# Expert rows turned by DMA moves and VectorE block transposes in place of TensorE transposes

**Trace summary.** The page is one execution under the profiler, slowest core; times in us unless marked ns, Lnnn a source line. Parts: engine busy times, 40 slices in busy tenths (PEclk is TensorE's granted clock), DMA queues, the critical chain, the costliest instruction groups (busy, mean ns, idle before and its releaser), DMA issues. The chain is left out here.

```text
span 1697.4 us, 34485 instructions
## 1 busy us (share of the span) xinstructions
PE 1643.4 (97%) x10879; PEld 1328.2 (78%) x10879; DVE 1069.8 (63%) x1892; ACT 751.6 (44%) x1364; POOL 749.9 (44%) x848
## 2 busy tenths in 40 slices
PE   9998999999999998999999999899999999999997
PEld 8886787888777776777777777678888888888876
DVE  6554566565566656977978987755464646436654
ACT  4334344344434425666655765524342424224542
POOL 3101433333333315898888866442451515215451
PEclk9999999999999997999999998999999999999999
DMA  8657666676676759887677775347655546346784
GB/s 250 212 213 216 184 194 171 192 202 194 178 202 194 180 160 184 195 189 179 164 166 183 167 167 181 103 114 249 200 161 160 179 139 212 105 147 204 232 261 108
DMA packets 192257, 309.52 MB, mean 182 GB/s; under 512 B 22248, under 2 KB 143800, under 8 KB 184192
## 3 DMA queue, kind: packets, MB, share of 16 engines
q1 hardware_dynamic: 172624, 227.16, 48.1%
q0 software_dynamic: 14768, 46.27, 11.2%
q10 hardware_dynamic: 4752, 34.61, 5.4%
HBM read 224.30 MB, written 83.66 MB: 181 GB/s over the span
## 5 line engine op out<-in xcount | busy, mean ns | idle before, releaser
L2190 ACT ACTIVATE a_prob<-a_st_bank 125x448 f32<-125x448 f32 x384 | 189.9, 544 | 150.0 <-PE a_st_bank L2012 142.6
L2302 DVE TENSOR_REDUCE part_max<-a_s_bank 112x1 f32<-112x500 f32 (+1 forms) x368 | 225.1, 670 | 38.5 <-PE a_s_bank L1989 27.7
L3045 DVE TENSOR_TENSOR e_u_sb<-o_or_u_bank,e_b_row 128x512 f32<-128x512 f32 x134 | 92.4, 689 | 224.5 <-PE o_or_u_bank L2782 222.9
L2780 PE MATMUL o_or_u_bank<-e_w_hi,e_xT_hi 128*128 128x512 f32 x520 | 207.3, 399 | 0.9 <-DVE e_w_lo L3038 0.4
L2782 PE MATMUL o_or_u_bank<-e_w_hi,e_xT_lo 128*128 128x512 f32 x520 | 204.4, 393 | 0.0
L2781 PE MATMUL o_or_u_bank<-e_w_lo,e_xT_hi 128*128 128x512 f32 x520 | 203.9, 392 | 0.0
L2862 ACT ACTIVATE e_g_hi<-e_g_bank 128x256 fp32r<-128x256 f32 x133 | 51.1, 384 | 341.1 <-PE e_g_bank L2789 341.1
L2962 POOL DMA_INDIRECT out<-l_rows,e_y_row x33 | 53.2, 1613 | 285.2 <-DVE l_rows L3088 144.9
L1830 POOL TENSOR_TENSOR a_part_sum<-a_prob 125x448 f32<-125x448 f32 x128 | 146.3, 1148 | 20.7 <-ACT a_prob L2190 20.4
L1047 POOL TENSOR_TENSOR m_prob_sum<-m_prob 112x224 f32<-112x224 f32 x128 | 93.7, 737 | 136.6 <-ACT m_prob L1289 128.5
L2938 POOL TENSOR_TENSOR e_w_lo<-e_w_raw,e_w_hi 128x1024 fp32r<-128x1024 f32 x28 | 102.5, 3671 | 49.0 <-ACT e_w_hi L2872 49.0
(11 more groups left out here) (449 smaller groups left out, 4308.3 us busy)
## 6 DMA issues: line engine op xcount, KB each, us to landing
e_w_raw<-L_ffn_Wl SPq DMA_DIRECT2D x96, 512.0 KB, 8.1
e_b_row<-L_ffn_bl ACTq DMA_DIRECT2D x33, 1024.0 KB, 5.3
m_c_in<-ctx POOLq DMA_DIRECT2D x12, 1000.0 KB, 6.2
v<-m_cv SPq DMA_DIRECT2D x48, 224.0 KB
a_v_sb<-v SPq DMA_DIRECT2D x32, 336.0 KB
m_q_st<-q SPq DMA_DIRECT2D x93, 112.0 KB, 3.1
m_k_st<-k SPq DMA_DIRECT2D x93, 112.0 KB, 3.1
first<-k SPq DMA_DIRECT2D x24, 375.0 KB, 5.5
```

The costliest lines, as they stand in the source:

```text
L2190: act.activation(prob[s % 2][:, hh, 2 * u:2 * u + 2, :], st_bank[n % SB][0:CR, 0:2 * S].rearrange("p (e q) -> p e q", e=2), ACT.Exp).then_ ...
L2302: dve.tensor_reduce(out, scores, AX.X, ALU.max).then_inc(s_free, 1)
L2780: pe.matmul(out, xT_hi[:, slot, k, :], w_h, start=(k == 0), stop=False)
```

**Starting point.**

| | before |
|---|---|
| median time, us | 1697.34 (1697.21 to 1701.4) |
| span of the profiled execution, us | 1697.4 |
| TensorE busy, whole span | 1643.4 us, 97% |
| VectorE busy | 1069.8 us, 63% |
| ScalarE busy | 751.6 us, 44% |
| GpSimd busy | 749.9 us, 44% |
| TensorE busy from 1300 to 1400 us | 99.91 us |
| VectorE busy in the same stretch | 50.63 us |
| ScalarE busy in the same stretch | 35.28 us |

**Task.**

```python
h_NM2H = jnp.einsum('md,ndh->nmh', x_MD, Wl1) + bl1[:, None, :]
a_NMH, b_NMH = (h_NM2H[..., :H], h_NM2H[..., H:])
y_NMD = jnp.einsum('nmh,nhd->nmd', jax.nn.silu(a_NMH) * b_NMH, Wl2) + bl2[:, None, :]
...
y_MD = jnp.einsum('mn,nmd->md', ew_MN, y_NMD)
```

**Patch.** The feature that stands in partition p of block k is now feature 4p + k, where it was 128k + p. The rows of the first expert weight are laid out on the host to match, and the two sets of rows that TensorE still turns (those of steps 0 and 1) are read with a stride of four. From step 2 on the rows take another way. At the end of the last quarter of step st ScalarE issues 16 DMAs, each of which moves a block of 32 partitions x 128 floats of the rows of step st + 2 from `x_in` to another partition group of `x_moved_sb`. At the start of the first quarter of step st + 1 VectorE waits for all 16 and transposes the tile in blocks of 32 x 32, back into `x_in`; the hi and lo parts are then taken from there and no longer from a PSUM bank. The two PSUM banks of the turned rows become one, and GpSimd waits on `t_free` before it fetches.

```diff
--- before.py
+++ after.py
@@ -52,6 +52,11 @@
 
     whole = rows // DMA * DMA
     return [(0, whole), (whole, rows)] if whole < rows else [(0, rows)]
+
+
+def features(rows, k):
+
+    return rows.rearrange("p (n k) -> p k n", k=KT)[:, k, :]
 
 
 def as_f32(ap):
@@ -2109,7 +2114,7 @@
                     pe.wait_ge(row_loaded[0], DMA)
                     bank = s_next("rows")
                     for kk in range(KT):
-                        last = pe.transpose(bank[:, P * kk:P * kk + P], rows[:, 0, P * kk:P * kk + P], ident[:, :])
+                        last = pe.transpose(bank[:, P * kk:P * kk + P], features(rows[:, 0, :], kk), ident[:, :])
                     last.then_inc(s_ready, 1)
 
                 def up(q, k0, k1):
@@ -2627,7 +2632,8 @@
         g_sb = c.sb("e_g_sb", [P, 2, HC])
         g_hi = c.sb("e_g_hi", [P, 2, HT, P], F32R)
         g_lo = c.sb("e_g_lo", [P, 2, HT, P], F32R)
-        t_bank = [c.bank(f"e_t_bank{i}") for i in range(2)]
+        t_bank = c.bank("e_t_bank")
+        x_moved_sb = zeros
         g_bank = [c.bank(f"e_g_bank{i}") for i in range(2)]
         y_bank = [c.bank(f"e_y_bank{i}") for i in range(2)]
         u_bank = experts["banks"]
@@ -2644,6 +2650,7 @@
         w2hi_ready, w2_ready, xhi_ready, up_ready, b1_loaded = (signals[n] for n in ("w2hi_ready", "w2_ready", "xhi_ready", "up_ready", "b1_loaded"))
         c.sems += w1_loaded + w2_loaded + x_loaded + b1_loaded + [w1hi_ready, w1_ready, x_row_ready, w2hi_ready, w2_ready, xhi_ready, up_ready]
         t_ready = c.sem("e_t_ready")
+        x_moved, x_turned = c.sem("e_x_moved"), c.sem("e_x_turned")
         t_free = c.sem("e_t_free")
         b2_loaded = [c.sem(f"e_b2_loaded{i}") for i in range(2)]
         u_free = c.sem("e_u_free")
@@ -2761,12 +2768,11 @@
 
             @block.tensor
             def _(pe):
-                def turn(st, slot, uses):
-
-                    pe.wait_ge(x_loaded[slot], uses * DMA)
-                    pe.wait_ge(t_free, st + 1)
+                def turn_second():
+
+                    pe.wait_ge(x_loaded[1], DMA)
                     for k in range(KT):
-                        last = pe.transpose(t_bank[slot][:, P * k:P * k + P], x_in[:, slot, P * k:P * k + P], ident[:, :])
+                        last = pe.transpose(t_bank[:, P * k:P * k + P], features(x_in[:, 1, :], k), ident[:, :])
                     last.then_inc(t_ready, 1)
 
                 def up(st, q, slot):
@@ -2802,7 +2808,6 @@
                     last.then_inc(down_done, 1)
 
                 def step(st, i, k):
-                    turn(st + 1, (k + 1) % 2, use(i, k, 1))
                     for q in range(HCH):
                         n = (q + 2) // HCH
                         up(*ahead(st, q, 2), (k + n) % 2)
@@ -2811,8 +2816,6 @@
 
                 def last_step(st, i, k):
 
-                    pe.wait_ge(t_ready, st + 2)
-                    pe.sem_inc(t_ready, 1)
                     for q in range(HCH):
                         if q + 2 < HCH:
                             up(st, q + 2, k % 2)
@@ -2826,7 +2829,6 @@
                             pe.sem_inc(gT_ready, 1)
                         down(st, q, k % 2)
 
-                pe.sem_inc(t_ready, 2)
                 pe.sem_inc(up_ready, HCH)
                 pe.sem_inc(down_done, HCH)
                 pe.sem_inc(gT_ready, 2)
@@ -2835,6 +2837,7 @@
                 pe.matmul(rank, places["ones"][:, 0:QR], te(before[:, FIRST_TILES:TILES, :]), start=False, stop=True)
                 pe.matmul(total, places["ones"][:, :], before[:, TILES, :], start=True, stop=True).then_inc(rank_ready, 1)
                 turn_gated(0, 0)
+                turn_second()
                 step(0, 0, 0)
                 pe.wait_ge(table_ready, 1)
                 last = pe.value_load(step_table[0:1, LAST_AT:LAST_AT + 1], min_val=0, max_val=LOOPS - 1)
@@ -2847,9 +2850,28 @@
 
             @block.scalar
             def _(act):
-                def turn(st, slot):
-                    act.wait_ge(t_ready, st + 2)
-                    act.activation(xT_hi[:, slot, :, :], t_bank[slot][:, :].rearrange("p (k n) -> p k n", k=KT), ACT.Copy).then_inc(xhi_ready, 1)
+                def rows_hi(st, slot):
+                    if isinstance(st, int):
+                        act.wait_ge(t_ready, 1)
+                        turned = t_bank[:, :]
+                    else:
+                        act.wait_ge(x_turned, st - 1)
+                        act.wait_ge(up_ready, st * HCH)
+                        turned = x_in[:, slot, :]
+                    act.activation(xT_hi[:, slot, :, :], turned.rearrange("p (k n) -> p k n", k=KT), ACT.Copy).then_inc(xhi_ready, 1)
+
+                def move_rows(st, slot, uses):
+
+                    act.wait_ge(x_loaded[slot], uses * DMA)
+                    if isinstance(st, int):
+                        for j in range(2):
+                            act.wait_ge(y_stored[j], DMA)
+                    else:
+                        act.wait_ge(x_turned, st - 2)
+                    for a in range(KT):
+                        for b in range(KT):
+                            act.dma_start(x_moved_sb[DH * b:DH * b + DH, P * a:P * a + P],
+                                          x_in[DH * a:DH * a + DH, slot, P * b:P * b + P]).then_inc(x_moved, DMA)
 
                 def silu(st, q):
                     act.wait_ge(g_done, st * HCH + q + 1)
@@ -2907,9 +2929,11 @@
                         else:
                             same_weights(st, q)
                         if q == 0:
-                            turn(st + 1, 1 - j)
+                            rows_hi(st + 1, 1 - j)
                         if q == 1:
                             load_b1(act, later, j)
+                        if q == HCH - 1:
+                            move_rows(st + 2, j, use(i, k, 2))
                         if q == 2:
                             act.wait_ge(b2_loaded[j], use(i, k, 0) * DMA)
                             act.wait_ge(y_row_ready, st * 2 + 2)
@@ -2925,6 +2949,7 @@
                 act.wait_ge(table_ready, 1)
                 run(act, step)
                 pairs = pairs_of(act)
+                act.wait_ge(x_moved, (pairs * 2 + 1) * (KT * KT * DMA))
                 for j in range(2):
                     act.wait_ge(b1_loaded[j], (pairs + 2 - j) * DMA)
                     act.sem_inc(slot_turn, 1)
@@ -2978,7 +3003,7 @@
                     pool.tensor_copy(y_weight[:, j:j + 1], table_sb[:, bass.ds(spot, 1), 1]).then_inc(y_row_ready, 1)
 
                 def step(st, i, k):
-                    pool.wait_ge(t_ready, st + 2)
+                    pool.wait_ge(t_free, st + 3)
                     pool.sem_inc(fetch_turn, 1)
                     fetch(st + 2, k % 2)
                     rows_and_weights(st, i, k)
@@ -3001,7 +3026,7 @@
                     pool.sem_inc(fetch_turn, 1)
                     pool.indirect_dma_start(out, bass.IndirectOffsetOnAxis(ap=y_row[:, j:j + 1], axis=0), zeros[:, :], None,
                                             compute_op=ALU.add).then_inc(y_stored[j], DMA)
-                pool.wait_ge(t_ready, 2)
+                pool.wait_ge(t_free, 3)
                 pool.sem_inc(fetch_turn, 1)
                 fetch(2, 0)
                 rows_and_weights(0, 0, 0)
@@ -3028,9 +3053,16 @@
 
             @block.vector
             def _(dve):
-                def turn(st, slot):
+                def turn_rows(st, slot):
+
+                    dve.wait_ge(x_moved, (st - 1) * (KT * KT * DMA))
+                    dve.transpose(x_in[:, slot, :].rearrange("p (k a i) -> p a k i", k=KT, a=KT),
+                                  x_moved_sb[:, :].rearrange("p (a j k) -> p a k j", a=KT, k=KT)).then_inc(x_turned, 1)
+
+                def rows_lo(st, slot):
                     dve.wait_ge(xhi_ready, st + 1)
-                    dve.tensor_tensor(xT_lo[:, slot, :, :], t_bank[slot][:, :].rearrange("p (k n) -> p k n", k=KT),
+                    turned = t_bank[:, :] if isinstance(st, int) else x_in[:, slot, :]
+                    dve.tensor_tensor(xT_lo[:, slot, :, :], turned.rearrange("p (k n) -> p k n", k=KT),
                                       as_f32(xT_hi[:, slot, :, :]), ALU.subtract).then_inc(t_free, 1)
 
                 def split_w1(st, q):
@@ -3066,6 +3098,8 @@
 
                 def quarter(st, i, k, q, other):
                     n = (q + 2) // HCH
+                    if q == 0 and other is not None:
+                        turn_rows(st + 1, (k + 1) % 2)
                     add_bias(*ahead(st, q, 2), (k + n) % 2, use(i, k, n))
                     gated_lo(*ahead(st, q, 1))
                     multiply(*ahead(st, q, 2))
@@ -3077,7 +3111,7 @@
                         with dve.Else():
                             same_weights(st + 1, q)
                     if q == 0:
-                        turn(st + 1, (k + 1) % 2)
+                        rows_lo(st + 1, (k + 1) % 2)
 
                 def finish(st, i, k):
                     j = k % 2
```

(2 more changed lines are left out.)

**Estimate beforehand.** TensorE, busy without a gap, was taken to bound the expert steps. About 105 us lost to new stalls and 12 us gained from removed transposes gave 1697 + 93 = 1790 us, between 1740 and 1845.

**Effect.** Slower: a run takes 18.5% more time than it did.

The changed kernel takes 2016.77 us (2012.24 to 2021.71) against 1699.37 us beside it on the same chip: 1.185 times the time before, with a 95% interval of 1.1832 to 1.1873. The profiled execution has a span of 2013.5 us.

What follows compares the result with a forecast made beforehand.

Steps and rivals of the forecast that it cites:

- the right wait: Head of the next step: VectorE waits for the moves' landing before its bias add, so TensorE stalls 2.4 us or more.
- The time of an issue: ScalarE's queue behind a step's last silu: one DMA issue takes 0.36 us with gaps, 5.8 us for all 16.
- The rest of the path: After the last issue: landing 2.0 us, transposes 0.7, bias add 0.7, silu 0.4, multiply 0.45, handoffs 0.3.
- The step before a change of expert: In 7 such steps two weight splits, 2.0 us, precede the issues and weights load: about 5 us each, 35 us.
- The gain of the removed TensorE transposes: Four transposes leave each step, the next matmuls start earlier: 31 steps give back 11 to 14 us if TensorE never waits.
- ScalarE's next hi part waits behind the issues too, but inside the same stall.: ScalarE's hi part of the gated values, next step: delayed by the issues, within TensorE's stall; no size of its own.

**Why the prediction was wrong.**

The prediction saw the right wait and was wrong on its size. It said that 16 DMA issues in a row would hold up the gated values that TensorE needs, and put the loss at 93 us, 1790 us in all. The loss was 317 us, more than three times that: 2016.77 us, outside 1740 to 1845. The cause of the measured outcome is that ScalarE issues 16 DMAs in a row behind the last silu of a step, which blocks its queue for 10.2 us in every step. With 4 issues for the same bytes at the same place the kernel took 1741.08 us, and with 16 issues of 8 rows of 2 KB, again the same bytes, 2048.52 us. (In both the rows land where they don't belong; they are tests only.) With the moves left out altogether it took 1708.9 us.

Below, a pair is the step before a change of expert and the step behind it, seven pairs in all; the 17 other steps, the last left out, are calm. A calm step grew from 17.9 to 26.3 us, a pair from 36.5 to 59.2 us.

- **The time of an issue, put at 0.36 us: the step that failed.** That came from a single bias load on the same queue, 0.34 us, and gave 5.8 us for all 16. A move took 0.61 us on ScalarE (median), their starts were 0.64 us apart, and the burst took 10.2 us, 4.4 us more. Most of this is the kind of DMA and not the row: the first move of each burst, with nothing right ahead of it on the queue, already took 0.53 us. The rows of the trace of before gave no such price. Stores that follow another DMA on SyncE's queue took 0.43 us there, and 16 of those would have made 6.9 us. The price didn't depend on what a move carries: 0.61 us with four times the bytes, 0.63 us with 8 rows of 2 KB.
- **The rest of the path, put at 4.6 us from the last issue to the gated values.** It measured 3.8 us (landing and start of the transposes 1.25, in place of the 2.0 taken for the landing alone). So the path was 13.9 us in place of 10.4, all of the surplus from the issues. TensorE came for the values 7.5 us behind the silu and not 8, as its own transposes no longer stood in front, and stalled 6.4 us in place of 2.4.
- **The clock, a term left out without a reason: the second step that failed.** After each stall of 6.4 us TensorE's granted clock was 0.50 for some 5 us, which cost 2.6 us a step. 6.4 and 2.6 less the 0.47 gained make 8.5 us; the calm steps lost 8.3.
- **The step before a change of expert, put at 5 us lost because two weight splits stand ahead of the issues.** A pair lost 22.8 us, 6.2 us more than two calm steps. The splits didn't hold up the issues: in the timeline the first issue started at 1313.58 and the last split ended at 1315.95. What was mis-sized is the landing: in all 14 steps of the pairs the transposes started 4.1 to 4.4 us behind the last issue, 3 us later than in a calm step, and twice 3 us is the surplus. The DMA engines were busier in such a wait (a share of 0.83 and 1.05, against 0.10 in a calm step), but no run shows which transfers made the landing late.
- **The gain of the removed TensorE transposes, put at 11 to 14 us.** Its size per step was right: with the moves left out a calm step is 0.47 us shorter. But that kernel took 1708.9 us, not less than before: the seven pairs are about 2 us longer each, where TensorE waits for VectorE, which has a pass of 1.08 us more (0.7 was taken). The prediction had no such term.
- **"ScalarE's next hi part waits behind the issues too, but inside the same stall."** True, and more weighty than the prediction made it: with VectorE's wait placed behind its multiply the kernel still took 1980.74 us. In the changed kernel the hi part started at 1354.63 and VectorE's transposes at 1353.97. Two paths of nearly the same length end in the same stall, and taking away one of them wins little.

The Trainium skill, page DMA: Bandwidth & Descriptors, section "Issuing engines are not separate DMA queues", says that issuing from several engines saves only the sequencer's time for starting a DMA, "which is usually small relative to the DMA itself". The runs here agree on where such time is paid: with the 16 moves issued from SyncE in place of ScalarE a calm step typically took 17.5 us in place of 26.3. They also show a case where it is not small: 0.61 us for each of 16 moves of 16 KB, 10.2 us for the burst, and 1.25 us from its end to the start of the transposes.

**What to carry to other kernels.**

Count the DMA issues that a change puts on a compute engine's queue, price them by DMAs of the same kind and in a row, and hold the sum against that engine's slack in the very quarter where they stand. If the trace at hand has no DMA of that kind, the price is open by far more than its rows suggest: here 0.61 us against 0.34. Fewer and larger moves are the first thing to try, as 4 issues in place of 16 took away 276 of the 317 us; a layout in which four moves put the rows right was not built here. Moving a burst to another queue helps only where nothing urgent stands behind it there: issued from SyncE the kernel took 1912.22 us, as the next expert's weights came late. A wait needn't be the only one of its length: before it is moved, look for the engine that would end second. And a stall of TensorE can cost more than its length: here 6.4 us of stall brought 2.6 us at the lower clock.

**What the runs showed of the hardware.**

A DMA issue in a burst of SBUF-to-SBUF moves took 0.61 us on ScalarE and 0.59 us on SyncE (medians of 528); the first of each burst took 0.53 and 0.54 us. The bias loads, which stand alone, took 0.35 us on either. Four times the bytes in a move left the price at 0.61 us. Why a move costs more than a bias load stays open; 8 partitions in place of 32 and pieces of 2 KB in place of 512 bytes did not make it cheaper (0.63 us). VectorE's 32 x 32 block transposes of a 128x512 fp32 tile, read with a stride of four elements, took 1.08 us against 0.69 us for an elementwise pass of that size. That VectorE transposes 32 x 32 blocks only and not a full 128 x 128 tile is stated in the Trainium skill, page VectorE: DVE Perf Modes, section "The three transpose paths"; it is why this route needs moves between partition groups at all. The moves, not the transposes, set its price here: 2016.77 us with them and 1708.9 us without.
